# Two of eight groups of shared-expert tokens move behind the routed experts

### Which function is being tuned?

```python
x = x + _L0_attn_ref(_layernorm(x), L0_attn_W)
x = x + _L0_ffn_ref(_layernorm(x), ...)      # below
x = x + _L1_attn_ref(_layernorm(x), ...)     # 16 heads of 8, linear bias capped at 8
x = x + _L1_ffn_ref(_layernorm(x), ...)

def _L0_ffn_ref(x, router_w, rg, ru, rd, sg, su, sd):   # E, K = 8, 2; H = 128
    ...
    capacity = max(int(CAP_FACTOR * T / E), 1)          # 640 slots per expert
    ...
    xg = xf[dispatch]
    gate = jax.nn.silu(jnp.einsum('ech,ehi->eci', xg, rg))   # 512 wide
    up = jnp.einsum('ech,ehi->eci', xg, ru)
    eout = jnp.einsum('eci,eih->ech', gate * up, rd)
    ...
    shared = jax.nn.silu(x @ sg) * (x @ su) @ sd             # 1024 wide, all tokens
    return shared + SCALE * routed.reshape(b, s, h)
```

### What was edited?

The shared experts' groups 6 and 7 leave the first loop (`NGM` is 6 in place of 8). Their 16 chunks are done after the routed experts: eight in a row, with a quarter of group 6's down products behind them, and the rest at fixed slots up to slot 20 of the sixteen-head stage. There they use one buffer for the gate and one for the up product. The constant rows for keys are copied during the routed stage and those for queries at its end, and the first sequence is replicated in two halves of eight heads. The fill of v3 with ones moves from VectorE to GpSimd, where it stands behind the bias strips and ahead of `places`. Buffers of the second attention are laid out anew.

```diff
+NGM = NG - 2
+CHUNKS = IS0 // P
+LATER = CHUNKS * (NG - NGM)
+LATER_FIRST = 8
+LATER_GATE = {8: -20, 9: -8, 10: -6, 11: 0, 12: 1, 13: 6, 14: 9, 15: 12}
+LATER_UP = {8: -20, 9: -8, 10: -6, 11: 0, 12: 3, 13: 8, 14: 10, 15: 13}
+LATER_SILU = {8: -19, 9: -8, 10: -6, 11: -3, 12: 1, 13: 6, 14: 9, 15: 12}
+LATER_PRODUCT = {8: -19, 9: -8, 10: -4, 11: 0, 12: 4, 13: 9, 14: 11, 15: 14}
+LATER_DOWN = [{-25: (1, 2, 3)}, {15: (0,), 17: (1,), 18: (2,), 19: (3,)}]
+LATER_ADD = [-18, 20]
...
-            for i in range(PARTS):
-                sp.dma_start(qs[n * i:n * i + n, c % RING], rows[0]).then_inc(qk3_in[c % RING], 16)
...
+            for lo, hi in ((0, NH // 2), (NH // 2, NH)) if c == 0 else ((0, NH),):
+                landed = rows_in if lo else qk3_in[c % RING]
+                if lo:
+                    sp.wait_ge(rows_in, ROWS_FIRST)
+                for i in range(PARTS):
+                    sp.dma_start(qs[n * i:n * i + n, c % RING, lo:hi], rows[0][:, lo:hi]).then_inc(landed, 16)
...
+        sp.wait_ge(rows_set, 1)
+        sp.wait_ge(gu_mm, 8 * NGM)
+        key_rows = (ks, LIN, slope_rows), (ks, LIN + PARTS, k_row), (ks, MROW, one_row)
+        constant_rows(key_rows, range(RING - 1))
+        sp.wait_ge(down_mm, NGM + E0)
+        constant_rows(((qs, LIN, q_row), (qs, LIN + PARTS, slope_rows)), range(RING))
         for k in range(2):
             sp.wait_ge(eo_out[k], 16 * CT * E0 // 2)
         load_given(0)
         load_given(1)
-        sp.wait_ge(rows_set, 1)
-        for r in range(RING):
...
         bias_strips()
+        for k in range(4):
+            pool.wait_ge(sent[k], 32 * NT // 4)
+        pool.wait_ge(rows_set, 1)
+        nc.gpsimd.memset(v3.rearrange("p b u h d -> p (b u h d)"), 1.0).then_inc(rows_set, 1)
...
-        pipelined(dve, shared, NG, 1, 4)
+        pipelined(dve, shared, NGM, 1, 4)
...
-        link(nc.vector.memset(v3.rearrange("p b u h d -> p (b u h d)"), 1.0))
+        def later_product(i):
+            dve.wait_ge(sil_done, BEGUN + i + 1)
+            dve.wait_ge(gu_mm, BEGUN + 2 * i + 2)
...
+            nc.vector.tensor_tensor(hidden_later[:, i % CHUNKS, :], sil[:, i % 2], bank[3][:], ALU.mult).then_inc(hid_done, 1)
...
+        for i in range(LATER_FIRST):
+            later_product(i)
...
+        def later_gate(i):
+            c = i % CHUNKS
+            pe.wait_ge(sil_done, BEGUN + i)
+            nc.tensor.matmul(bank[2][:], w_sg[:, P * c:P * c + P], xfT[:, 512 * (NGM + i // CHUNKS):512 * (NGM + i // CHUNKS) + 512],
+                             start=True, stop=True).then_inc(gu_mm, 1)
+        def later_up(i):
+            c = i % CHUNKS
+            pe.wait_ge(hid_done, BEGUN + i)
+            nc.tensor.matmul(bank[3][:], w_su[:, P * c:P * c + P], xfT[:, 512 * (NGM + i // CHUNKS):512 * (NGM + i // CHUNKS) + 512],
+                             start=True, stop=True).then_inc(gu_mm, 1)
...
+        for i in range(LATER_FIRST):
+            later_gate(i)
+            later_up(i)
+        later_down(0, 0)
```

More of the change, by code:

```diff
@@ L33 @@
 NG = NT // GT
+NGM = NG - 2
+CHUNKS = IS0 // P
+LATER = CHUNKS * (NG - NGM)
+BEGUN = CHUNKS * NGM + 8 * E0
 BIG = 3e38
@@ L47 @@
 RING = 4
+ROWS_FIRST = 16 * (5 * RING - 3)
 PR = 3 * HG
@@ L262, in _build @@
     xfT = carve([P, T])
-    used[0] += 2 * GT * (D + P)
     w_router = carve([P, E0])
@@ L268, in _build @@
     sil = carve([P, 2, GT * P])
+    after_sil = used[0]
+    hidden_later = carve([P, CHUNKS, GT * P])
+    used[0] = after_sil
     w_eg = carve([P, 2, I0])
@@ L284, in _build @@
     ks = carve([P, RING, NH, SEQ], BF16)
+    prT3 = carve([P, PR, QT, SEQ])
+    oTu = carve([P, NH // HG, SEQ])
+    rinv3 = carve([P, QT, NH])
+    o3 = carve([P, QT, D])
+    oT3 = carve([P, SEQ])
+    bn5 = carve([P, 2, QT, 6])
+    mv5 = carve([P, 2, QT, 2])
+    h5 = carve([P, 2, QT, D])
+    h5T = carve([P, SEQ])
     given = carve([P, 2, 2 * QT, D])
@@ L292, in _build @@
     part = carve([P, 2, PARTS, SEQ], BF16)
-    v3 = carve([P, VRING, QT, NH, TILE])
     biased = [rt[k].rearrange("p t e -> p (t e)") for k in range(4)]
@@ L299, in _build @@
     max_rows = carve([P, 2, SEQ], BF16)
[L300 to L308, removed]
+    v3 = carve([P, VRING, QT, NH, TILE])
     used[0] = max(used[0], after_routed)
@@ L524, in load_weights @@
             if alive(e - 2, E0):
-                sp.wait_ge(down_mm, NG + e - 1)
+                sp.wait_ge(down_mm, NGM + e - 1)
             sp.dma_start(w_eg[:, p], t["L0_ffn_rg"][bass.ds(e, 1)].rearrange("a d f -> d (a f)")).then_inc(ew_in[p], 16)
@@ L545, in replicate @@
         def replicate(c):
+            if c == 2:
+                sp.wait_ge(rows_in, ROWS_FIRST + 128)
             wait_apart(sp, (parts_done, c + 1), *([(qk3_in[(c - 2) % RING], 128 * ((c - 2) // RING + 1))] if c >= 2 else []))
@@ L553, in replicate @@
             n = PARTS * HD
-            for i in range(PARTS):
-                sp.dma_start(qs[n * i:n * i + n, c % RING], rows[0]).then_inc(qk3_in[c % RING], 16)
[L558 to L561, removed]
+            for lo, hi in ((0, NH // 2), (NH // 2, NH)) if c == 0 else ((0, NH),):
[4 more added lines that the diff above has]
+                    sp.dma_start(qs[n * i:n * i + n, c % RING, lo:hi], rows[0][:, lo:hi]).then_inc(landed, 16)
+                    left = n - HD * i
+                    sp.dma_start(ks[n * i:n * i + left, c % RING, lo:hi], rows[1, HD * i:n][:, lo:hi]).then_inc(landed, 16)
+                    if i:
+                        sp.dma_start(ks[n * i + left:n * i + n, c % RING, lo:hi], rows[1, 0:HD * i][:, lo:hi]).then_inc(landed, 16)
         def load_given(c):
@@ L569, in load_given, with constant_rows @@
                          back_dram[2 * SEQ * c:2 * SEQ * (c + 1)].rearrange("(u p k) d -> p u (k d)", u=QT, p=P)).then_inc(given_in[c % 2], 16)
+        def constant_rows(rows, rings):
+            for dst, first, src in rows:
+                for r in rings:
+                    sp.dma_start(dst[first:first + PARTS, r], src[0:PARTS * NH]).then_inc(rows_in, 16)
+        sp.wait_ge(rows_set, 1)
[4 more added lines that the diff above has]
+        constant_rows(((qs, LIN, q_row), (qs, LIN + PARTS, slope_rows)), range(RING))
         for k in range(2):
@@ L574, in _ @@
         load_given(1)
-        sp.wait_ge(rows_set, 1)
-        for r in range(RING):
-            for dst, first, src in ((qs, LIN, q_row), (qs, LIN + PARTS, slope_rows), (ks, LIN, slope_rows),
-                                    (ks, LIN + PARTS, k_row), (ks, MROW, one_row)):
-                sp.dma_start(dst[first:first + PARTS, r], src[0:PARTS * NH]).then_inc(rows_in, 16)
         load_given(2)
@@ L582, in _ @@
         load_given(3)
-        sp.wait_ge(rows_in, 16 * 5 * RING)
         replicate(1)
@@ L587, in _ @@
                 load_given(c + 4)
+            if c + 2 == RING - 1:
+                sp.wait_ge(gu_mm, BEGUN + 2 * LATER)
+                constant_rows(key_rows, (RING - 1,))
             if alive(c + 2, BATCH):
@@ L741, in give_back @@
             p = e % 2
-            wait_apart(pool, (back_rows_done, e + 1), (down_read, NG + e + 1))
+            wait_apart(pool, (back_rows_done, e + 1), (down_read, NGM + e + 1))
             for j in range(CT):
@@ L1090, in shared @@
             for c in range(8):
-                if alive(g, NG):
-                    product(8 * g + c, c % 2, hidden[:, p, c, :], g - 1 if alive(g - 2, NG) else None)
+                if alive(g, NGM):
+                    product(8 * g + c, c % 2, hidden[:, p, c, :], g - 1 if alive(g - 2, NGM) else None)
                     if isinstance(g, int):
@@ L1095, in shared @@
                 d, q = g - 1, 1 - p
-                if c == 4 and alive(d, NG):
+                if c == 4 and alive(d, NGM):
                     dve.wait_ge(down_mm, d + 1)
@@ L1107, in routed @@
                     c, half = k // 2, k % 2
-                    product(8 * NG + 8 * e + k, half, hidden_e(q)[:, c, HALF * half:HALF * half + HALF], NG + e - 1 if alive(e - 2, E0) else NG)
+                    product(8 * NGM + 8 * e + k, half, hidden_e(q)[:, c, HALF * half:HALF * half + HALF], NGM + e - 1 if alive(e - 2, E0) else NGM)
                 d = s - 2
                 if k == 4 and alive(d, E0):
-                    dve.wait_ge(down_mm, NG + d + 1)
+                    dve.wait_ge(down_mm, NGM + d + 1)
                     if alive(d - 2, E0):
@@ L1121, in _, with later_add @@
         link(nc.vector.tensor_scalar(bqk[:, 0:1], bqk[:, 0:1], QK_SCALE, None, ALU.mult))
-        link(nc.vector.memset(v3.rearrange("p b u h d -> p (b u h d)"), 1.0))
+        def later_product(i):
+            dve.wait_ge(sil_done, BEGUN + i + 1)
+            dve.wait_ge(gu_mm, BEGUN + 2 * i + 2)
+            if i % CHUNKS == 0:
+                dve.wait_ge(down_mm, NGM + E0 + i // CHUNKS)
+                dve.wait_ge(back_rows_done, E0)
+            nc.vector.tensor_tensor(hidden_later[:, i % CHUNKS, :], sil[:, i % 2], bank[3][:], ALU.mult).then_inc(hid_done, 1)
```

(72 more changed lines are left out.)

### What did one profiled run look like?

One profiled execution on the slowest core, in us unless ns is written; L12 is line 12 of the kernel. 1 busy time (PEld: TensorE's weight loads), 2 busy tenths in 40 slices (PEclk: granted clock), 3 DMA queues, 4 the chain that ended last, 5 costly groups with the idle time before them and its releaser, 6 DMA issues.

```text
span 898.0 us, 18143 instructions
## 1 busy us (share of the span) xinstructions
PE 765.4 (85%) x5344; PEld 531.4 (59%) x5344; DVE 499.3 (56%) x1801; ACT 414.1 (46%) x1021; POOL 456.0 (51%) x820
## 2 busy tenths in 40 slices
PE   4787989998898999991278999989999899639994
PEld 3676756565566677771134556655656555339994
DVE  4877473332222323234186888988879774246662
ACT  3455232222222323231114778777867667426662
POOL 4411306777760043343424677668786645435663
PEclk9999699999999999996555999999999999859998
DMA  9999998111200123301574445545554400622220
GB/s 235 191 218 188 186 187 165 41 45 40 65 0 15 50 81 120 107 28 55 120 132 87 97 107 110 110 97 108 114 113 87 96 17 2 215 58 55 60 59 15
DMA packets 102696, 87.00 MB, mean 97 GB/s; under 512 B 8061, under 2 KB 93264, under 8 KB 100316
## 3 DMA queue, kind: packets, MB, share of 16 engines
q1 hardware_dynamic: 96204, 74.58, 42.5%
q0 software_dynamic: 5600, 11.12, 4.0%
q10 hardware_dynamic: 816, 0.39, 0.2%
HBM read 43.65 MB, written 42.00 MB: 95 GB/s over the span
## 4 chain that ended last, share of the span: by engine, by line
PE 72%; DVE 9%; issue 5%; DMA 5%; ACT 3%; POOL 2%; SPq 2%; another core or an unknown queue 1%; DVEq 0%; ACTq 0%; POOLq 0%
PE bank L1691 10%; PE bank L1692 10%; PE bank L1795 7%; PE bank L1842 7%; PE bank L1714 6%; PE bank L1823 5%; PE bank L1743 4%; PE bank L1957 4%; PE bank L1967 4%; DVE rt L1165 3%; DMA arena<-arena 2%; PE bank L1826 2%; SPq L579 2%; PE bank L1644 2%; PE bank L1854 1%
## 5 line engine op out<-in xcount | busy, mean ns | idle before, releaser
L1087 DVE TENSOR_TENSOR arena<-arena,bank 128x512 f32<-128x512 f32 (+1 forms) x128 | 74.9, 586 | 192.3 <-ACT arena L1414 169.8
L1444 ACT ACTIVATE arena<-bank 128x512 f32<-128x512 f32 x256 | 152.0, 596 | 59.3 <-PE bank L1823 31.1
L1414 ACT ACTIVATE arena<-bank 128x512 f32<-128x512 f32 (+1 forms) x128 | 65.9, 517 | 210.7 <-PE bank L1692 186.5
L1165 DVE CUSTOM_DVE_ANT_0 rt<-bank,alibi 128x256 f32<-128x256 f32 x288 | 109.4, 420 | 39.9 <-PE bank L1795 27.4
L1795 PE MATMUL bank<-arena 72*128 72x256 bf16 (+1 forms) x512 | 107.9, 296 | 27.5 <-DVE arena L1165 15.0
L1691 PE MATMUL bank<-arena 128*128 128x320 f32 (+2 forms) x256 | 115.2, 532 | 7.7 <-DVE arena L1087 5.9
L1823 PE MATMUL bank<-arena 81*128 81x256 bf16 x512 | 108.1, 284 | 7.0 <-DMA arena<-arena 4.5
L1692 PE MATMUL bank<-arena 128*128 128x320 f32 (+2 forms) x256 | 110.9, 514 | 0.0
L807 POOL TENSOR_TENSOR arena<-arena 128x234 f32<-128x234 f32 (+2 forms) x192 | 84.2, 471 | 28.1 <-ACT arena L1444 28.1
L1795 PEld LDWEIGHTS bank<-arena 72*128 72x128 bf16 (+1 forms) x512 | 39.5, 103 | 90.4 <-DVE arena L1165 39.5
L1160 DVE TENSOR_REDUCE arena<-bank 128x2 f32<-128x512 f32 x112 | 76.6, 689 | 23.9 <-PE bank L1795 22.6
(11 more groups left out here) (267 smaller groups left out, 1398.3 us busy)
## 6 DMA issues: line engine op xcount, KB each, us to landing
sorted_rows<-empty_row SPq DMA_DIRECT2D x1, 16896.0 KB
arena<-qk_parts SPq DMA_DIRECT2D x64, 192.0 KB
qk_parts<-arena SPq DMA_DIRECT2D x16, 384.0 KB, 2.9
back_rows<-empty_row SPq DMA_DIRECT2D x1, 4096.0 KB, 40.3
arena<-back_rows SPq DMA_DIRECT2D x16, 256.0 KB, 2.8
arena<-qk_parts SPq DMA_DIRECT2D x32, 128.0 KB
arena<-in_w SPq DMA_DIRECT2D x2, 2048.0 KB
xg_rows<-empty_row SPq DMA_DIRECT2D x1, 2580.0 KB, 27.1
```

The lines of the kernel that those rows point to most:

```text
L1087: nc.vector.tensor_tensor(out, sil[:, k, 0:out.shape[1]], bank[4 + k][:, 0:out.shape[1]], ALU.mult).then_inc(hid_done, 1)
L1165: last = nc.vector.tensor_tensor_reduce(biased[n % 2 * QT + u], bank[n % 2][:, SEQ * u:SEQ * u + SEQ], alibi[:, h, P * (1 - u):P * (1 - u) ...
L1414: nc.scalar.activation(sil[:, k, 0:width], bank[2 + k][:, 0:width], ACT.Silu).then_inc(sil_done, 1)
L1444: nc.scalar.activation(prT3[:, n % PR].rearrange("p k t -> p (k t)"), bank[2 + n % 2][:], ACT.Exp).then_inc(exp3_done, 1)
```

### How long did it take before?

| What | us |
|---|---|
| Median time of 3 runs | 898.65 |
| Time of the profiled execution; its span | 900.48; 898.0 |
| TensorE busy in the span (share) | 765.4 (85%) |
| VectorE, ScalarE, GpSimd busy | 499.3, 414.1, 456.0 |
| TensorE busy in 165 to 220, of 55.0 (granted clock 1.00) | 50.98 |
| TensorE busy in 300 to 360, of 60.0 (granted clock 1.00) | 60.00 |
| TensorE busy in 400 to 440, of 40.0 (granted clock 0.65) | 11.56 |
| TensorE busy in 440 to 480, of 40.0 (granted clock 0.54) | 25.28 |
| TensorE busy in 520 to 600, of 80.0 (granted clock 1.00) | 76.01 |
| TensorE idle before the first transpose for the heads | 17.57 |
| SyncE issues the 20 copies of constant rows, from 415.03 | 15.51 |
| VectorE fills v3 with ones, at 406.98 | 4.33 |

### What happened to the run time?

Run time went down by 2.1%.

The changed kernel takes 877.46 us (median of 10 runs, 875.35 to 884.54), the kernel before in the same comparison 896.99 us; the ratio is 0.9793, 95% interval 0.9758 to 0.9827, so 2.1% or about 19 us are gained. Executions more than 1.5% longer than the fastest of their kernel are left out of every ratio, and of the medians in the experiments.

What follows compares the result with a forecast made beforehand. TensorE was taken to set the pace up to the end of the expert stage. 41 - 16 - 3 = 22 us gained, plus 2 at the heads' stage, less about 2 for new waits, gave 877 us, range 865 to 889.

Steps and rivals of the forecast that it cites:

- 41 us off ahead of the routed experts: Shared experts: two groups fewer, 20.9 us each, bring the first routed transposes from 287.7 to about 246 us.
- A pause of 16 us: Third expert's transposes: due near 258 us, tokens there only at 274.5, so TensorE stalls about 16 us.
- 3 us for a lower clock after the pause: Routed experts: the granted clock may halve for a while after the stall, costing 3 us.
- the prediction had 22: When the last down products begin: 41 - 16 - 3 = 22 us of lead are left.
- 4 us from reading the first eight heads ahead: Start of the heads' stage: replicating eight heads of the first sequence first may give 4 us.
- 2 us given back to a fuller queue: Start of the heads' stage: the fuller queue takes 2 us back.
- did not fit the wait as forecast: Before the first score: eight chunks and a down product, 15.6 us, fit the 17.6 us in which TensorE waited.
- 4 us for the work left among the first scores: First scores: the five chunks and four down products left there cost about 4 us more.
- 4 us back by the clock: First scores: a clock that stays up may give 4 us back.
- 2 us for new waits: Whole sum: about 2 us taken off the 24 us gain for new waits, no place named.
- stay at half, as it feared: First scores: clock stays at half, the moved 16 us become 32; with a longer stall, 902 us; slower by over 1% 0.03.
- the forecast was 22: Whole kernel: gain of 22 + 2 = 24 us, less about 2 for new waits.

### Why the prediction came out

The prediction was 877 us with a range of 865 to 889; measured were 877.46 us. The direction and the mechanism held, several terms of the sum did not have the size that was given, and that the number was met so closely is partly luck.

**The main cause.** Taking two of eight groups of tokens out of the loop ahead of the routed experts brought the first routed expert forward by 42 us, and 15 us of this were lost at once: the third expert's tokens reuse the first expert's buffer, the load waits until GpSimd has taken that expert's row numbers, and GpSimd does this only after the strips of bias and the fill of v3. In the kernel before that was done at 265 us, with the third expert due at 299 us, and cost nothing; after the change it was done at 269 us with the third expert due at about 257 us, and TensorE stood still for 15.05 us. With the row numbers taken ahead of strips and fill the pause was gone and the kernel took 856.3 us, against 872.4 us for the changed kernel beside it; with the fill alone moved behind the row numbers, 866.1 us. What is left, 27 us at the third expert's transposes, is the gain in these traces.

- **41 us off ahead of the routed experts.** 42.3 us in the trace: a group costs its gate, up and down products there (20.9 us), since TensorE hardly pauses.
- **A pause of 16 us.** 15.05 us, at the transposes and for the reason that were named. The fill on GpSimd took 4.37 us.
- **3 us for a lower clock after the pause.** Too much. The transposes ran at the lower level (1.33 us for five in place of 0.71); by 275.4 us the products were at 0.70 us for each row of two again, as before the change. From the third transposes to the next down products it took 4.25 us in place of 2.70: 1.55 us. So 25.5 us were left at the last down products, where the prediction had 22.
- **Start of the heads' stage: 4 us from reading the first eight heads ahead, 2 us given back to a fuller queue.** Both were too small; the net, 2.9 us in place of 2, hides it. Last down products to the write of the first sequence's parts grew by 3.3 us (31.5 to 34.8), write to first score fell by 6.2 us (15.7 to 9.5). The first stretch grew because the eight moved chunks did not fit the wait as forecast: on TensorE one began every 1.97 us and not every 1.72, and VectorE came to the first sequence's rows only behind the eighth product, 21.3 us after the last down products began in place of 17.2. Putting the replication back in one piece brought the second stretch to 15.1 us with the constant rows still ahead, so the halves did it.
- **4 us for the work left among the first scores, 4 us back by the clock.** First score to first turned score took 31.75 us in place of 27.84, 3.9 us more, as forecast in sum, but the moved chunks alone do not account for it: with only one group moved, and none of its work there, the stretch took 31.3 us. In both there is a wait that the kernel before does not have, for the third sequence's transposes behind the first score (1.8 and 2.7 us): the first score now comes before that sequence is ready. This wait is not the whole cause either: with the replication in one piece it was absent and the stretch took 31.5 us. From the first turned score to the third sequence's transposes of row maxima 2.4 us came back (33.4 to 31.0), at a granted clock of 0.83 in place of 0.71. The moved chunks are not shown to be the cause of that: with only one group moved the stretch took 29.2 us, at 0.93.
- **2 us for new waits.** The wait just named is the one that the traces show.

Among the first scores the granted clock stayed up, as the prediction hoped, and did not stay at half, as it feared. Windows of the changed kernel, TensorE alone (busy us and count, granted clock, DMA share, GB/s), first score to first turned score in the second row:

```profile
395.00:418.00 23.00, 17.82 (x95) 0.93 0.28 64
418.00:450.00 32.00, 27.72 (x160) 1.00 0.72 129
450.00:466.00 16.00, 15.22 (x87) 0.69 0.59 119
```

and of the kernel before:

```profile
446.00:474.00 28.00, 20.01 (x74) 0.56 0.67 122
474.00:493.00 19.00, 18.27 (x90) 0.50 0.48 98
493.00:527.00 34.00, 33.01 (x312) 0.98 0.51 102
```

With the moved chunks filling the waits the granted clock was 1.00 where it had been 0.56; with only one group moved, and nothing to fill them, it was 0.55. Behind the first turned score it fell to 0.69 in the changed kernel.

By the two traces the terms come to 25.5 + 2.9 - 3.9 + 2.4 = 26.9 us, near the 27.6 us between their spans. The medians differ by 19.5 us only, and the forecast was 22. So the close agreement between 877 and 877.46 is in part luck: the terms that were seen make 5 us more than forecast, and single executions scatter by several us. One reason is seen in the traces: the time of the first routed transposes lay between 239.7 and 259.5 us in kernels with the same work ahead of them. In the latest TensorE had waited 14.1 us for VectorE in the shared groups, in the trace of the changed kernel 4.8 us. Why VectorE is late in some executions is not settled.

That a second group brought little while the pause stood is seen from another side: with only one group moved the kernel took 880.1 us, a ratio to the kernel before of 0.9796 (0.9706 to 0.9887), against 0.9793 with two. The work of the second group itself is nearly hidden at its new place: from the last down products to the third sequence's transposes of row maxima it took 104.8 us with one group moved and 105.4 to 107.0 us with two. The times do not confirm this: with that work left out altogether the kernel took 865.1 us, 12 us less by the medians and 18 us by the ratios, with executions 14 us apart.

### What carries over to other kernels?

When a stage is shortened, look for work of other engines that used to end within it unseen: list what the next stage waits for, with the time at which each is ready in the old trace, and shift only the stage's own start. Here row numbers that had been ready 34 us before the transposes turned into 15 us of pause, and the cure was an order on an engine that the profile shows idle nearly half the time (GpSimd, busy 53%). And before moving a second piece of work, see how much slack the first one leaves: with one group moved, the third expert's transposes came 13.6 us after the row numbers, and a second group takes 20.9 us more off.

### What was not expected?

- The pause took up delays of the stages ahead. In one execution the shared groups ran late and the first routed transposes came at 259.5 us in place of 245.4, yet the third expert's came at 271.05 us in place of 272.21. A wait on another engine can make a kernel look steadier than the stages ahead of it are.
- A busy TensorE does not come back to the full clock at the same rate each time. After the pause of 15 us it worked for 3.2 us at a mean granted clock of 0.52 and then at 1.00. In the kernel before it was busy for 18.27 of 19 us among the scores at a granted clock of 0.50, and in the changed kernel for 10.15 of 10.15 us from 456.28 us on. The Trainium skill describes two levels in "TensorE: Matmul & The Clock Gate" (Part 1: The HAM clock gate), 1.2 and 2.4 GHz. The trace agrees: five transposes take 1.33 or 0.71 us, and the mean of 0.69 from 450 to 466 us is a mixture, 0.99 up to 456.28 us and 0.50 behind it.
